# A transformer block with adaptive modulation: modulation blocks moved into attention, x loaded ahead

## The diff under test

Late modulation leaves the projection stage: single blocks of 512 KB are loaded into three buffers and worked on by VectorE inside attention groups 0 to 6, every fifth step from step 8. The silu row goes from PSUM to SBUF, and by way of DRAM to a copy for attention. Two more PSUM banks become accumulators. Chunk 0 grows all four value units in its lead loop; chunk 1's transposes go among its own products. x of chunks 1 to 3 is loaded right behind the lead, each into a place of its own but the last. VectorE takes four of GpSimd's low parts of Wq. The gates are made at the start of group 7.

```diff
-LATE_IN = (2, 4, 4, 4, 2)
+LATE = NBLK - BLK_PER_PIECE * LEAD
+LATE_BUFS = 3
+LATE_GROUPS = HKV - 1
+LATE_IN = [LATE // LATE_GROUPS + (g < LATE % LATE_GROUPS) for g in range(LATE_GROUPS)] + [0]
+LATE_FIRST, LATE_STRIDE = 8, 5
+LEAD_SLOT = (0, 1, 2, 3, 4, 5, 6, 2)
+ACC_BANKS = (0, 1, 2, 3, 6, 7)
...
+                def load_late(j):
+                    if j >= LATE_BUFS:
+                        sp.wait_ge(mod_out, BLK_PER_PIECE * LEAD + j - LATE_BUFS + 1)
+                    first = (BLK_PER_PIECE * LEAD + j) * P
+                    sp.dma_start(stage_l[j % LATE_BUFS][:, :], io["wmodT"][first:first + P, :]).then_inc(late_in[j % LATE_BUFS], 16)
...
-                load_piece(("mod", 0))
                 sp.dma_start(wk_raw[:, :, :], rows(io["wk"])).then_inc(wk_in, 16)
                 sp.dma_start(wv_raw[:, :, :], rows(io["wv"])).then_inc(wv_in, 16)
-                for j in range(1, 4):
-                    load_piece(("mod", j))
-                load_x(1, 0)
...
+                for j in range(5):
+                    load_lead(j)
+                sp.wait_ge(silu_copied, 1)
+                sp.dma_start(SILU[0:1, :], silu[0:1, :]).then_inc(silu_out, 16)
+                for j in range(5, LEAD):
+                    load_lead(j)
+                for half in range(2):
+                    load_x(1, half)
                 load_rope(0)
...
                 for half in range(2):
                     load_x(2, half)
+                for half in range(2):
+                    load_x(3, half)
...
                 for g in range(HKV):
                     shift_rows(g)
                     if g == 0:
...
+                        sp.dma_start(silu_late[:, :], SILU[0:1, :].broadcast_to((P, C))).then_inc(silu_in, 16)
+                        for j in range(LATE_BUFS):
+                            load_late(j)
+                    for j in range(sum(LATE_IN[:g]), sum(LATE_IN[:g + 1])):
+                        if j + LATE_BUFS < LATE:
+                            load_late(j + LATE_BUFS)
...
                     if g and g + NST - 1 < HKV:
                         sp.wait_ge(scores_ready, g * NS)
                         load_q(g + NST - 1, loaded[(g + NST - 1) % NST])
                         load_k(g + NST - 1, slice(0, T), loaded[(g + NST - 1) % NST])
...
+                    g, s = divmod(n, NS)
+                    if s >= LATE_FIRST and (s - LATE_FIRST) % LATE_STRIDE == 0:
+                        late = (s - LATE_FIRST) // LATE_STRIDE
+                        if late < LATE_IN[g]:
+                            late_block(sum(LATE_IN[:g]) + late)
+                    if n == LATE_GROUPS * NS:
+                        final_gates()
...
-                    for u, _, a in v_units(0)[:PART_V]:
+                    for u, _, a in v_units(0):
                         v_part(0, u, a, k, k + 1)
...
                 for n in range(1, CHUNKS):
-                    for u, _, m in rot_units(n):
-                        rot_product(n, u, m)
+                    for k in range(KB):
+                        if PART_LAG + k < KB and n == 1:
+                            turn(1, PART_LAG + k)
+                        if n > 1 and k < TURN_LATE:
+                            turn(n, KB - TURN_LATE + k)
+                        for u, _, m in rot_units(n):
+                            rot_part(n, u, m, k, k + 1)
                     for u, _, a in v_units(n):
-                        if n + 1 < CHUNKS:
-                            turn(n + 1, 2 * a)
-                            turn(n + 1, 2 * a + 1)
                         v_part(n, u, a, 0, KB)
+                        if n + 1 < CHUNKS and a:
+                            for k in range(2 * a - 2, min(2 * a, KB - TURN_LATE)):
+                                turn(n + 1, k)
```

More of the change, by code:

```diff
@@ L55, with seq @@
 CHUNKS = NKV
-M_PER_PIECE = 2
 MOD_ORDER = [i * KB + k for k in range(KB) for i in range(2)] + list(range(2 * KB, NBLK))
 LEAD = KB
-LATE = NBLK // BLK_PER_PIECE - LEAD
-LATE_IN = (2, 4, 4, 4, 2)
[L62 to L88, removed]
+LATE = NBLK - BLK_PER_PIECE * LEAD
[4 more added lines that the diff above has]
+LEAD_SLOT = (0, 1, 2, 3, 4, 5, 6, 2)
+LEAD_BEFORE = (None,) * 7 + (2,)
+WQ_PIECES = 4
+M_PER_PIECE = QB // WQ_PIECES
+TURNS = [(n, k) for n in range(CHUNKS) for k in range(KB)]
+def seq(n, k):
+    return TURNS.index((n, k))
+LAST_TURN = [max(seq(n, k) for k in range(KB)) for n in range(CHUNKS)]
 WK_SPLIT, WV_SPLIT = 0, 1
@@ L93 @@
 PART_LAG = 2
-PART_V = 2
+TURN_LATE = 3
 def first_unit(n):
@@ L116, with bank_of, unit_before @@
 UNIT_OF.update({u: ("v", i) for n in range(CHUNKS) for u, i, _ in v_units(n)})
+ACC_BANKS = (0, 1, 2, 3, 6, 7)
+def bank_of(u):
+    return (u - first_unit(CHUNKS)) % 4 if u >= first_unit(CHUNKS) else ACC_BANKS[u % len(ACC_BANKS)]
+def unit_before(u):
+    if u >= first_unit(CHUNKS) + 4:
+        return u - 4
+    return u - len(ACC_BANKS)
 UNITS_PER_STEP = CH // P
@@ L274, in program @@
         xb = [at(a, f"xb{half}", [P, TT // 2, C]) for half, a in enumerate((144, 152))]
+        xc = [at(a, f"xc{half}", [P, TT // 2, C]) for half, a in enumerate((56, 64))]
         wk = at(112, "wk", [P, 2, KB, KV], F32R)
@@ L278, in program @@
         wv_raw = at(24, "wv_raw", [P, KB, KV])
-        stage = [at(a, f"stage{i}", [P, BLK_PER_PIECE, C]) for i, a in enumerate((56, 64, 32, 40, 168))]
+        stage = [at(a, f"stage{i}", [P, BLK_PER_PIECE, C]) for i, a in enumerate((56, 64, 168, 160, 180, 190, 0))]
+        silu = at(8, "silu", [P, C])
+        stage_q = [at(a, f"stage_q{i}", [P, KB, M_PER_PIECE * P]) for i, a in enumerate((56, 64, 48, 72))]
         hf = at(12, "hf", [P, 2, CH])
@@ L296, in program @@
         o = at(178, "o", [P, CH])
+        silu_late = at(184, "silu_late", [P, C])
+        stage_l = [at(a, f"stage_l{i}", [P, C]) for i, a in enumerate((188, 136, 140))]
         den = at(180, "den", [P, CH])
@@ L357, in program @@
         c_in = sem("c_in")
-        stage_in = [sem(f"stage_in{b}") for b in range(len(LEAD_SLOTS))]
+        stage_in = [sem(f"stage_in{j}") for j in range(LEAD)]
+        wq_in = [sem(f"wq_in{p}") for p in range(WQ_PIECES)]
+        late_in = [sem(f"late_in{b}") for b in range(LATE_BUFS)]
+        silu_out = sem("silu_out")
+        silu_in = sem("silu_in")
+        silu_copied = sem("silu_copied")
         wk_in = sem("wk_in")
@@ L363, in program @@
         wlo_done = sem("wlo_done")
+        wq_lo = sem("wq_lo")
         c_exp = sem("c_exp")
@@ L371, in program @@
         xb_in = [sem(f"xb_in{half}") for half in range(2)]
+        xc_in = [sem(f"xc_in{half}") for half in range(2)]
         rope_in = sem("rope_in")
@@ L377, in program @@
         h_hi = sem("h_hi")
[L378 removed]
+        h_lo = sem("h_lo")
         acc_done = sem("acc_done")
@@ L482, in _, with load_lead @@
             def _(sp):
[L483 to L498, removed]
+                def load_lead(j):
+                    if LEAD_BEFORE[j] is not None:
+                        sp.wait_ge(mod_out, BLK_PER_PIECE * (LEAD_BEFORE[j] + 1))
+                    if LEAD_SLOT[j] == 5:
+                        sp.wait_ge(silu_row, 1)
+                    src = io["wmodT"][j * BLK_PER_PIECE * P:(j + 1) * BLK_PER_PIECE * P, :].rearrange("(a p) c -> p a c", p=P)
+                    sp.dma_start(stage[LEAD_SLOT[j]][:, :, :], src).then_inc(stage_in[j], 16)
@@ new lines, in load_late, with load_wq @@
+                def load_late(j):
[3 more added lines that the diff above has]
+                    sp.dma_start(stage_l[j % LATE_BUFS][:, :], io["wmodT"][first:first + P, :]).then_inc(late_in[j % LATE_BUFS], 16)
+                def load_wq(p):
+                    if p == 0:
+                        sp.wait_ge(tp_done, LAST_TURN[2] + 1)
+                    if p == 2:
+                        sp.wait_ge(tp_done, LAST_TURN[3] + 1)
+                    src = rows(io["wq"])[:, :, p * M_PER_PIECE * P:(p + 1) * M_PER_PIECE * P]
+                    sp.dma_start(stage_q[p][:, :, :], src).then_inc(wq_in[p], 16)
@@ L500, in load_x @@
                 def load_x(n, half):
-                    if n >= 2 and half == 0:
-                        sp.wait_ge(tp_done, (1 if n == 2 else n) * KB)
+                    if n == 2 and half == 0:
+                        sp.wait_ge(mod_out, 2 * BLK_PER_PIECE)
+                    if n == 3 and half == 0:
+                        sp.wait_ge(tp_done, LAST_TURN[0] + 1)
                     src = io["x"][n * CH:(n + 1) * CH, :].rearrange("(a p) c -> p a c", p=P)
                     part = slice(half * TT // 2, (half + 1) * TT // 2)
-                    sp.dma_start((xb if n == 1 else xa)[half][:, :, :], src[:, part, :]).then_inc((xb_in if n == 1 else xa_in)[half], 16)
+                    place, landed, _ = X_AT[n]
@@ L559, in _ @@
                     load_x(2, half)
+                for half in range(2):
+                    load_x(3, half)
+                sp.dma_start(mask_f[:, :, :], io["mask"]).then_inc(mask_in, 16)
```

(209 more changed lines are left out.)

158 lines of the change are left out of this document (65 added, 93 removed).

## The program it belongs to

```python
mod = (silu(c) @ wmod).reshape(2, 6, 1, 1024)         # c (2,1024), wmod (1024, 6144)
sa, ca, ga, sb, cb, gb = (mod[:, i] for i in range(6))
ga, gb = ((2 * (g >= 0) - 1) * maximum(abs(g), 0.25) for g in (ga, gb))
h = layernorm(x) * (1 + ca) + sa                      # x (2, 2048, 1024)
x = x + ga * attention(h, Wq, Wk, Wv, Wo)             # causal, rotary, 32 heads of 32, 8 kv heads
h = layernorm(x) * (1 + cb) + sb
x = x + gb * (h @ W.T + b + low_rank(h))              # the low rank is chosen by a gate
```

## Baseline

| | |
|---|---|
| time, median of 3 | 721.03 us (720.04 to 727.87) |
| the profiled execution's own time | 717.06 us |
| its span, slowest of 8 cores | 714.7 us (703.4 to 714.7) |
| PE busy | 602.6 us (84%) |
| DVE busy | 424.9 us (59%) |
| ACT busy | 274.3 us (38%) |
| POOL busy | 291.8 us (41%) |
| chain that ended last | PE 62%, DMA 15%, DVE 9%, POOL 5%, SPq 4% |

### Profiler output for the unedited kernel

How to read it: one execution, slowest core, us unless ns; L and a number is a source line. 1 busy time by engine, 2 the same in 40 slices (tenths; PEclk the granted TensorE clock), 3 DMA queues, 4 the chain that set the end, 5 groups by cost and what they waited for, 6 DMA issues and landing times.

```text
span 714.7 us, 9908 instructions; the slowest of 8 cores (703.4 to 714.7 us)
## 1 busy us (share of the span) xinstructions
PE 602.6 (84%) x3884; PEld 392.8 (55%) x3884; DVE 424.9 (59%) x762; ACT 274.3 (38%) x512; POOL 291.8 (41%) x168
## 2 busy tenths in 40 slices
PE   2569796699503985899999999999999899979997
PEld 2458595589402654445454545454544446858785
DVE  4786654841624784466767676767674550757342
ACT  0424570442020000455555555646555433352310
POOL 1423761546060012353636465464646445241000
PEclk8587899699855998699999999999999899998999
DMA  7996668472876731004021131304000431740011
GB/s 228 318 311 203 183 178 262 130 255 81 281 212 164 172 91 61 1 1 78 13 47 46 24 68 18 73 7 85 3 1 3 134 117 21 262 146 1 30 41 48
DMA packets 82769, 78.54 MB, mean 110 GB/s; under 512 B 58081, under 2 KB 64609, under 8 KB 81954
## 3 DMA queue, kind: packets, MB, share of 16 engines
q1 hardware_dynamic: 82722, 77.91, 38.4%
HBM read 67.27 MB, written 10.49 MB: 109 GB/s over the span
## 4 chain that ended last, share of the span: by engine, by line
PE 62%; DMA 15%; DVE 9%; POOL 5%; SPq 4%; ACT 2%; issue 2%; DVEq 0%; ACTq 0%; POOLq 0%
PE ps L1422 14%; PE ps L1436 11%; PE ps L1396 10%; PE ps L1584 8%; DMA stage<-in_wmodT 7%; PE ps L1363 5%; PE ps L1447 5%; PE ps L1379 3%; DMA stage_g<-in_wT 3%; PE ps L1470 2%; DMA xa<-in_x 2%; POOL wq L687 2%; DVE stage L1023 2%; DVE stats L1031 1%; SPq L498 1%
## 5 line engine op out<-in xcount | busy, mean ns | idle before, releaser
L1119 DVE TENSOR_REDUCE maxp<-ps 128x1 f32<-128x512 f32 (+2 forms) x320 | 182.7, 605 | 103.0 <-PE ps L1396 63.5
L951 ACT ACTIVATE probs<-ps 128x512 f32<-128x512 f32 (+1 forms) x320 | 162.3, 533 | 152.0 <-PE ps L1425 77.6
L771 POOL TENSOR_TENSOR probs<-probs,probs 128x1920 f32<-128x1920 f32 (+3 forms) x64 | 151.9, 2378 | 125.1 <-ACT probs L951 116.6
L1422 PE MATMUL ps<-qst,kst 98*128 98x512 f32 (+1 forms) x320 | 138.2, 439 | 11.7 <-POOL kst L747 10.0
L1396 PE MATMUL ps<-kst,qst 96*128 96x512 f32 (+2 forms) x320 | 125.6, 410 | 10.4 <-DMA qst<-q_scratch 6.9
L1422 PEld LDWEIGHTS ps<-qst,kst 98*128 98x128 f32 x320 | 61.4, 193 | 87.8 <-ACT probs L951 53.4
L1023 DVE CUSTOM_DVE_ANT_0 stage<-stage,ps 128x1024 f32<-128x1024 f32 x48 | 56.6, 1218 | 68.3 <-DMA stage<-in_wmodT 68.1
L1436 PE MATMUL ps<-probs,v 128*32 128x512 f32 (+15 forms) x1024 | 86.0, 409 | 0.0
L1363 PE MATMUL ps<-hT_own,wq 128*128 128x512 f32 x192 | 52.5, 421 | 31.0 <-DVE mod L1023 31.0
L1396 PEld LDWEIGHTS ps<-kst,qst 96*128 96x128 f32 x320 | 63.6, 201 | 15.6 <-DMA qst<-q_scratch 7.6
L1363 PEld LDWEIGHTS ps<-hT_own,wq 128*128 128x128 f32 x192 | 38.3, 205 | 39.1 <-issue 31.4
(11 more groups left out here) (117 smaller groups left out, 656.0 us busy)
## 6 DMA issues: line engine op xcount, KB each, us to landing
stage<-in_wmodT SPq DMA_DIRECT2D x24, 1024.0 KB, 12.4
xa<-in_x SPq DMA_DIRECT2D x6, 1024.0 KB, 10.5
kst<-k_scratch SPq DMA_DIRECT2D x24, 256.0 KB, 4.6
qst<-q_scratch SPq DMA_DIRECT2D x96, 64.0 KB, 3.0
k_scratch<-qhl SPq DMA_DIRECT2D x8, 512.0 KB, 4.3
stage<-in_wq SPq DMA_DIRECT2D x4, 1024.0 KB, 6.7
q_scratch<-qhl SPq DMA_DIRECT2D x8, 512.0 KB, 3.3
stage_g<-in_wo SPq DMA_DIRECT2D x8, 512.0 KB, 3.7
```

The lines of the kernel that those rows point to most:

```text
L771: nc.gpsimd.tensor_tensor(both, both, probs[second % PB][:, 2 * j + 1:NT, :, :], ALU.add).then_inc(pair_added, 1)
L951: nc.scalar.activation(probs[tile % PB][:, u0:u1, :, :].rearrange("p u h r -> p (u h r)"), s_exp[:, n % 2, 0:(u1 - u0) * P], ACT.Exp, scal ...
L1119: nc.vector.tensor_reduce(maxp[:, g % 2, u, t0 // ROUND_TILES:t0 // ROUND_TILES + 1], s_max[:, r % RING_BUFS, 0:(t1 - t0) * P], AX.X, ALU. ...
L1422: ins = nc.tensor.matmul(s_exp[:, n % 2, 0:(u1 - u0) * P], kst[i][0:3 * D + 2, k * P:(k + 1) * P], qst[i][0:3 * D + 2, u0:u1, :], start=Tr ...
```

## Forecast, written ahead of the run

Until the first score product at 229.4 us, a chain of loads and norms, not TensorE, was taken as the bound. 721 minus 49 us won there plus 10 lost in attention gave 682; predicted 681 us, range 660 to 703.

## On the chip

The kernel now needs 13.3% more time.

| | before | after |
|---|---|---|
| time, median | 722.16 us (720.04 to 727.87) | 819.5 us (817.69 to 820.46) |
| ratio, 95% interval | | 1.133 (1.126 to 1.140) |
| span, slowest of 8 cores | 714.7 us | 818.6 us |
| granted clock, range over the cores | 0.899 to 0.930 | 0.828 to 0.866 |

The kernel became 97 us slower, where about 40 us less was forecast. In some executions of any of these kernels one die shows a lower clock and the time is longer; an upper end such as 683.65 us beside a median of 674.46 is from these.

The account below looks back on a forecast made before the run.

Parts of the forecast that it names:

- The stage before attention: From start to first score product: a chain of loads and norms; product at about 180 us instead of 229.4, 49 us won.
- the query chain: After chunk products at 150 us: query unit 5.5, rotate, split and GpSimd's queue 6, store 6.68, twelve q issues 8.55, landing 3.
- What waits behind the late loads: Attention groups 1 to 3: twelve q and three k issues delay shift rows step 40 needs; 3 to 4 us each, about 10.
- The late blocks: In attention: 32 blocks of 1.21 us fit beside maxima leaving VectorE near 70% busy; four score banks cover one block's delay.
- The strongest way to no gain: Attention: each late block delays a maximum TensorE awaits, 39 us, plus the queue's 10; time stays 721 us; within 1%: 0.04.

## Looking back

### Why the prediction was wrong

**The outcome and its main cause.** The change takes 16 MB of modulation weights out of the stage before attention and works on them inside attention. The stage before attention got 47 us shorter and the rest 151 us longer: 819.5 us against 722.2. The main cause is the order of the one DMA queue: in groups 1 to 5 of attention, the loads of q and k for the group after next stood behind late weight loads that each wait for a block on VectorE, and TensorE waited 57.7 us for those keys. With these loads issued ahead of the late ones, and nothing else changed, the kernel took 730.7 us: 89 us of the loss in one edit. That is more than the direct waits, because the clock came back in part: in groups 1 to 6 of attention TensorE's idle time fell from 73 to 78 us over the eight cores to 11 to 14, and its own work on the same 1,830 recorded matmuls from 265 to 298 us (granted clock 0.74 to 0.82) to 251 to 254 us (0.90 to 0.92).

**The stage before attention: right, but for the lead.** The forecast had the first score product at about 180 us instead of 229.4: weight loads of the lead worked off at 49 us, the first chunk's products done near 60, three more chunks at 30 us each to 150, then the query chain. The lead ended at 54.1 us, but the chunks' products ended at 61.9 and 152.3 us and the first score product came at 182.2. The description of the stage before the change was rough: the forecast called the DMA queue full and TensorE busy at 5 to 8 tenths, and up to 229.4 us the DMA engines were in fact busy 70% of the time and TensorE 145 us, with slices of 0 to 9 tenths. No term of the sum hangs on it.

**What waits behind the late loads: the mechanism was seen, its reader was not.** This is the step that failed. The prediction said that twelve q and three k loads follow the last late load and delay the shift rows needed at step 40, for 3 to 4 us in three groups, about 10 us. It asked only when the shift rows were needed. The first reader is another: the maxima of the group after next begin at step 32 of the present group, and they need the very keys that are being held up. By the prediction's own steps the last of these loads is issued at about step 39 (block of step 28 and 11 steps of issues); with 0.95 us a step and the 4.6 us that a key load took to land, an estimate of some 11 us of waiting in each of the first three groups was within reach. Measured were five waits of up to 14.3 us, 57.7 in all, where 10 was put down. The prediction also gave attention a full clock throughout and so no term for a lower one, which made TensorE's own work in groups 1 to 6 longer by 38 to 70 us over the eight cores.

**The late blocks: wrong in length and in effect.** It said that 32 blocks of 1.21 us fit beside the maxima. That length came from blocks whose silu row lay in PSUM; the change puts it in SBUF. In attention a block took 2.39 us on average and up to 4.52: 25 of the 32 met an addition of GpSimd and ended 1.07 to 1.10 us after it, and the other seven took 1.21 us. With q and k ahead and the blocks replaced by sums with one input, over the same columns and loads, the time fell from 730.7 to 688.1 us. So 1.2 us of work does fit, as the prediction argued (groups 1 to 6 took 229 us at full clock, 228 before the change), and the wait does not: 43 us. Of the 38 us that it cost in these groups, 13 are idle time of TensorE and 25 its own work at a clock of 0.90 in place of 1.00 (slowest cores). The rule that an operation of VectorE with two inputs in SBUF contends with a GpSimd operation that reads SBUF, as a lock held for the whole instruction, and that `tensor_reduce` never does, is in the Trainium skill, "SBUF — State Buffer", section "Who interferes with whom". This case agrees: 1.08 us behind the end of the addition, 1.16 to 1.21 us for every one-input sum. The wait reaches the lead too: its first block met GpSimd's low part of Wv and took 4.87 us, its 16 blocks took 28.5 us in place of 19.5, and the last ended at 54.1 us, not at the 49 forecast.

**The strongest way to no gain was priced at 721 us.** It let every late block delay TensorE by 1.21 us, 39 us in all. That is near the 43 us measured for the blocks, but by luck: they cost it through a wait for GpSimd, and their 1.21 us of work cost nothing. The nearly 100 us by which the kernel is slower still than 721 are for the most part the queue's 89.

**A third cost was not in the sum.** The gates are now stored at the start of group 7, just ahead of the loads of Wo. With the first two costs removed, TensorE waited 16.3 us for Wo; with the stores moved behind those loads the time fell from 688.1 to 674.5 us. In the change as made, slower for other reasons, that wait was only 3.7 us, so this cost was mostly hidden there.

The account, each cost with those before it removed: 819.5, minus 89 (queue and clock), minus 43 (wait for GpSimd), minus 14 (gate stores) is 674, against 722 before. The last two steps were measured without the multiplication by the silu row, so 674 us is what the schedule leaves room for, not the time of a complete kernel; a product-sum that keeps the multiplication and does not wait for GpSimd was not tried.

### What to carry to other kernels

When work that waits for a slow consumer enters a DMA queue in program order, list everything that stands behind it, and for each the step of its first reader, which in a pipelined kernel can be the work of the group after next. Issue what is already free to go ahead of what must wait. When an operand moves from PSUM to SBUF, take the duration anew: an operation of VectorE with both inputs in SBUF also paid here for whatever GpSimd addition was running, 3 us at the worst, whatever its own size.

### What the runs showed of the hardware

- A VectorE product-sum with both inputs in SBUF ended 1.08 us after the GpSimd addition it had met (4.07 and 1.91 us long in place of 1.21). Cut to 128 columns it ended 0.15 us after it, and so still took up to 3.49 us, and 0.27 when free. With one input in PSUM it showed no such wait (in the kernel before, three blocks ran beside a GpSimd operation of 4.86 us and took 1.22 us each), and a sum with one input at all did not either (32 of 1.16 to 1.21 us).
- GpSimd waits as well: its product of `o_raw` and `rden` took 1.28 us before the change. After it, when it began just as the addition before it ended and a block that had waited for that addition ran, it took 2.25 us and ended 1.13 us after the block (440.14 to 442.39, the block to 441.26).
- Gaps cost more than their length. Over the same 1,830 matmuls of groups 1 to 6, TensorE was idle for 0.3 us and worked 228 us at a clock of 1.00 before the change, and was idle for 73 us and worked 298 us at 0.74 after it. With shorter blocks and nearly the same idle time (71 us) it worked 264 us at 0.82; with the whole blocks and 13 us idle, 254 us at 0.90. All of these are of the slowest core.
- Two stores of 4 KB, whose target rows take one float from each partition at a time, took 19.2 us to land at the start of group 7 (14.3 us alone in the kernel before), and the small loads issued behind them took 6.2 and 13.1 us to issue, against 0.4 and 0.9 us without them ahead. Three loads of 512 KB right behind them landed after 22.9 us in place of 4.3, though the DMA engines were only 19% busy over those 20 us (512 to 532 us). The Trainium skill, "DMA: Bandwidth & Descriptors", section "Rules for kernel authors", says that a strided last dimension becomes one descriptor per element. The trace agrees as far as packets show it: while only these two stores ran in the kernel before (299 to 316 us), 2,082 packets moved some 0.03 MB, 2,080 of them under 512 B, for 2,048 floats.
